# Graph layer and attention block on one core: when one-hots are made, which tiles are summed behind the last table, how block numbers are read, when weights are loaded

**Trace summary.** How to read it: one execution, slowest core, us unless ns; L and a number is a source line. 1 busy time by engine, 2 the same in 40 slices (tenths; PEclk the granted TensorE clock), 3 DMA queues, 4 the chain that set the end, 5 groups by cost and what they waited for, 6 DMA issues and landing times.

```text
span 2140.1 us, 34094 instructions
## 1 busy us (share of the span) xinstructions
PE 2027.1 (95%) x12526; PEld 1893.6 (88%) x12526; DVE 1289.4 (60%) x2391; ACT 702.3 (33%) x1011; POOL 977.4 (46%) x893
## 2 busy tenths in 40 slices
PE   6999999867799999999999999999999999999997
PEld 5777677326799999999999999999999999999995
DVE  5786665654555655555665655556556555555565
ACT  2113333431333333333333333333333333333342
POOL 2555554740444434444444445444444444444444
PEclk9999999558899999999999999999999999999999
DMA  4456775670122111211122111211121111211121
GB/s 150 144 189 233 245 247 158 188 263 21 68 75 91 67 63 63 82 63 63 63 85 80 66 63 63 82 63 63 63 99 66 66 63 65 79 63 63 49 85 43
DMA packets 51063, 208.65 MB, mean 97 GB/s; under 512 B 6172, under 2 KB 10300, under 8 KB 35778
## 3 DMA queue, kind: packets, MB, share of 16 engines
q1 hardware_dynamic: 37730, 164.42, 21.1%
q0 software_dynamic: 13280, 43.53, 6.7%
HBM read 184.83 MB, written 23.09 MB: 97 GB/s over the span
## 4 chain that ended last, share of the span: by engine, by line
PE 80%; DVE 5%; POOL 5%; DMA 4%; issue 3%; ACT 2%; SPq 0%; DVEq 0%; POOLq 0%; ACTq 0%
PE ps L1168 23%; PE ps L1170 23%; PE ps L1169 23%; PE ps L1370 5%; PE ps L1423 3%; POOL tile_val L490 3%; DMA msg<-h_table,row_i 2%; POOL msg L507 2%; PE ps L1241 1%; ACT wr_h L580 1%; PE ps L1242 1%; DVE wr_l L766 1%; DMA wr_raw<-in_w_rel_t 1%; DVE msg_l L766 1%; DMA w_raw<-in_w 0%
## 5 line engine op out<-in xcount | busy, mean ns | idle before, releaser
L1168 PE MATMUL ps<-z_h,w_h 128*128 128x314 f32 x2048 | 641.0, 313 | 3.8 <-DVE acc L1025 3.8
L1170 PE MATMUL ps<-z_h,w_l 128*128 128x314 f32 x2048 | 630.0, 308 | 0.0
L1169 PE MATMUL ps<-z_l,w_h 128*128 128x314 f32 x2048 | 627.6, 306 | 0.0
L515 POOL TENSOR_TENSOR w_l<-w_raw,w_h 128x512 fp32r<-128x512 f32 x256 | 335.1, 1337 | 224.3 <-ACT w_h L580 220.2
L1168 PEld LDWEIGHTS ps<-z_h,w_h 128*128 128x128 f32 x2048 | 386.3, 189 | 5.8 <-DVE acc L1025 3.9
L1169 PEld LDWEIGHTS ps<-z_l,w_h 128*128 128x128 f32 x2048 | 387.2, 189 | 0.2
L1170 PEld LDWEIGHTS ps<-z_h,w_l 128*128 128x128 f32 x2048 | 385.8, 188 | 0.0
L542 POOL TENSOR_TENSOR prob<-prob,srec 125x400 f32<-125x400 f32 x160 | 136.8, 855 | 486.1 <-DVE srec L1048 486.1
L1025 DVE TENSOR_TENSOR acc<-acc,ps 128x314 f32<-128x314 f32 x512 | 239.3, 478 | 124.5 <-PE ps L1170 124.4
L675 ACT ACTIVATE prob<-prob 125x400 f32<-125x400 f32 x160 | 86.0, 537 | 528.0 <-DVE prob L1044 528.0
L559 POOL TENSOR_TENSOR zacc<-zacc,zsq 128x628 f32<-128x628 f32 x128 | 197.6, 1544 | 134.5 <-ACT zsq L700 134.5
(11 more groups left out here) (225 smaller groups left out, 3474.1 us busy)
## 6 DMA issues: line engine op xcount, KB each, us to landing
w_raw<-in_wz_w SPq DMA_DIRECT2D x64, 1024.0 KB, 4.8
wq_raw<-in_wq_t SPq DMA_DIRECT2D x32, 1024.0 KB, 6.7
h_table<-hout SPq DMA_DIRECT2D x80, 250.0 KB
wr_raw<-in_w_rel_t SPq DMA_DIRECT2D x17, 1024.0 KB, 9.9
brow<-bqk_rows SPq DMA_DIRECT2D x32, 195.3 KB
wkv<-in_w_kv SPq DMA_DIRECT2D x4, 1024.0 KB
brel<-in_b_rel SPq DMA_DIRECT2D x16, 250.0 KB
msg<-h_table,row_i POOLq DMA_INDIRECT x166, 5.7
```

The source lines that it names most:

```text
L515: pool.tensor_tensor(w1_l[f][:, h, :], w1_raw[:, h, :], w1_h[f][:, h, :].bitcast(F32), ALU.subtract).then_inc(S["w1_lo"], 1)
L1168: pe.matmul(dst, lh, rh, start=start, stop=False)
L1169: pe.matmul(dst, lh, rl, start=False, stop=False)
L1170: return pe.matmul(dst, ll, rh, start=False, stop=stop)
```

**Timings so far.**

| what | before |
|---|---|
| time, median of 3 runs (lowest to highest) | 2145.01 us (2142.06 to 2145.45) |
| the profiled execution: its own time, and its span | 2141.84 us, 2140.1 us |
| TensorE (PE) matmuls busy | 2027.1 us, 95% |
| VectorE (DVE) busy | 1289.4 us, 60% |
| GpSimd (POOL) busy | 977.4 us, 46% |
| granted TensorE clock, 300 to 350 us | 0.97 |
| granted TensorE clock, 350 to 400 us | 0.82 |
| granted TensorE clock, 400 to 450 us | 0.57 |
| granted TensorE clock, 450 to 500 us | 0.59 |
| PE busy in these 50 us, in the same order | 46.45, 43.81, 41.85, 28.31 us |

**Computes.**

```python
h_self = input @ W_self.T + b_self
H_all = jnp.einsum('rod,nd->rno', W_rel, input) + b_rel[:, None, :]      # 16 tables, 625 x 512
msg_to_heads = H_all[rel, tails]                                         # first direction, 10000 rows
msg_to_tails = H_all[rel + R, heads]                                     # second direction, 10000 rows
agg = jax.ops.segment_sum(msg_to_heads, heads, num_segments=N) + jax.ops.segment_sum(msg_to_tails, tails, num_segments=N)
return jax.nn.relu(h_self + agg)
```

```python
x = x + _L0_gnn_ref(_layernorm(x, axis=-1), src, dst, edge_type_8, ...)
x = x + _L0_ffn_ref(_layernorm(x, axis=-1)[None], ...)[0]
```

**Patch.** The one-hots of a sort step are made two table blocks ahead of the step instead of one, in four buffers instead of three; the tile one-hots move to space held by earlier scratch, and so wait for it. The sort begins at block 13 instead of 11. Of the 83 tiles of the first direction 67 are spread over the table blocks 45 to 78, and the last 16 are summed behind block 79; VectorE splits 8 of those 16 before it drains block 79 and 8 after. TensorE reads the block numbers of 28 tiles at once instead of 8. The loads of the next stage's weights (wkv, wq, w1) wait until ScalarE has taken its part of all 166 tiles, instead of waiting for the sum of tile 158.

```diff
-SK = 3
+SK = 4
@@
-    tile_hot = early.put("tile_hot", [EP, SK, SB, MC])
+    tile_hot = Shelf(msg_at).put("tile_hot", [EP, SK, SB, MC])
+    assert SK * SB * MC <= (2 * NB + 1) * MT
@@
-    SORT_AT = [2 * NB + 1 + q * (6 * NB - 1) // SQ for q in range(SQ)]
-    FIRST_AT = R * NB + 4
-    TILES_AT = [FIRST_AT + t * (R2 * NB - FIRST_AT) // MD for t in range(MD)]
-
-    RL = 8
+    SORT_AT = [2 * NB + 3 + q * (6 * NB - 3) // SQ for q in range(SQ)]
+    FIRST_AT, LAST_AT = R * NB + 5, R2 * NB - 1
+    PARKED = MD - 2 * MR
+    TILES_AT = [FIRST_AT + t * (LAST_AT - FIRST_AT) // PARKED if t < PARKED else LAST_AT for t in range(MD)]
+
+    RL = 28
@@ SyncE
-        sp.wait_ge(S["seg_mm"], 2 * MD - MR)
+        sp.wait_ge(S["msg_hi"], 2 * MD)
         for kb in range(KB):
             sp.dma_start(wkv[:, kb, :], w_kv[:, kb, :]).then_inc(S["kv_in"], 16)
@@ VectorE, hots(q)
             if q == 0:
                 dve.wait_ge(S["consts"], 9)
+                dve.wait_ge(S["vals_ready"], 3)
@@ VectorE
         for n in range(NB + 1, 2 * NB):
+            for q in range(SQ):
+                if SORT_AT[q] == n + 2:
+                    hots(q)
             drain(n)
@@
             for n in range(NB * i, NB * (i + 1)):
                 for q in range(SQ):
-                    if SORT_AT[q] == n + 1:
+                    if SORT_AT[q] == n + 2:
                         hots(q)
-                for t in range(MD):
+                for t in range(MD - MR):
                     if TILES_AT[t] == n:
                         split_msg(t)
                 drain(n)
@@
-        for t in range(MD, 2 * MD):
+        for t in range(MD - MR, 2 * MD):
             if t == MD + MR:
                 lo_a1()
             split_msg(t)
```

**After the run.** About level: a run takes 0.40% less time than it did.

| | before | after |
|---|---|---|
| median of 12 runs each (lowest to highest) | 2145.18 us (2142.06 to 2149.77) | 2137.14 us (2131.77 to 2140.76) |
| ratio after / before | | 0.9960, 95% interval 0.9950 to 0.9971 |
| the profiled execution: its own time, and its span | 2141.84 us, 2140.1 us | 2136.16 us, 2134.4 us |
| granted TensorE clock, mean of the profiled execution | 0.962 | 0.962 |

The kernel is 0.40% (6 to 11 us) faster. Of the 5.7 us between the two profiled executions 3.8 lie ahead of the row in which VectorE finishes the sums, which begins at 475.38 us before and at 471.62 us after; the other 1.9 lie behind it, where no line was changed.

The account below looks back on a forecast made before the run. The change was taken to act between about 60 and 475 us, where TensorE builds sixteen tables and sums messages GpSimd gathers. Terms -8.3 + 6 - 3 - 2 = -7.3 gave 2138 us, between 2129 and 2146.

Parts of the forecast that it names:

- Late loads: End of the gathers: with weight loads held back, the last message arrives 8.3 us earlier; the weights' delay should be hidden.
- Parking: Behind the last table: TensorE needs about 14 us for sixteen tiles worth 7.4 us; charged 6 us.
- the last eight gathers: Behind the last table: 0.95 us each and more, 3.70 us to land, beginning only as VectorE's splits free buffers.
- 6 us by which parking ends the last table earlier: Last table: ends some 6 us earlier, buying little because only sixteen gathers can run before TensorE frees buffers.
- Sort: In the sort: at most 4.3 us of TensorE's waiting is lost; 3 us credited.
- Register reads: Fewer register reads: credited with 2 us, a guess that no row carries.
- The strongest way to be slower: Half-idle parked run drops TensorE's clock; sixty own-weight matmuls take twice 14 us, giving 2152 us; slower 0.10.

**Why the prediction was right, and which of its terms were off.**

**The main cause.** Holding the weight loads back until all messages are split is the part that makes up the measured gain; the rest of the change holds a gain (the sort) and a loss (the parking) that cancel. With that line alone the kernel took 2138.89 us against 2144.78 us (ratio 0.9965, 0.9950 to 0.9981); with everything but that line it took 2144.95 us (ratio 1.0003, 0.9992 to 1.0013). The whole change has ratio 0.9960 (0.9950 to 0.9971). The mechanism is in the traces: a gather issued between 400 and 445 us lands in 3.7 us (median), but the last one on the chain took 12.04, 11.10 and 11.13 us in the three traces in which 6 MB of weights were issued from 3.5 us ahead of it until just behind it, and 4.45, 4.15 and 4.23 us in the three in which they were issued when the messages had been split. While it was in flight the 16 DMA engines were busy for 0.99 of the time before the change and for 0.48 after it. Behind the last message only the place of the loads was changed, and from the row in which VectorE finishes the sums to the end all six traces take 1663 to 1666 us, so the 7 us go to the end.

The Trainium skill, page "DMA: Bandwidth & Descriptors", section "Issuing engines are not separate DMA queues", says that transfers started by SyncE, ScalarE or GpSimd all run on the same 16 DMA engines and interleave. By that page the last gather shares its engines with the loads although GpSimd issued it and SyncE issued them; the landings of 11 to 12 against 4 us agree.

**The forecast, term by term.** 2138 us were forecast, between 2129 and 2146; measured were 2137.14 us. The sum was -8.3 (loads) + 6 (parking) - 3 (sort) - 2 (register reads). By the runs the loads gave 6 to 8 us, the parking cost 4 to 5, the sort gave 4.5 and the rest 1 to 2.5. The signs and the largest term were right; that the sum came within 1 us is partly luck, as the errors offset each other.

- *Late loads, -8.3 us.* The mechanism was right and the size near: alone they gave 5.9 us by the medians and 7.5 us by the ratio (4 to 11), and with the loads put back early in the changed kernel 7.8 us were lost (2144.95 against 2137.14 us). That the later arrival of the weights is hidden also held: they were issued at 468.76 us, the products with them began at 510.05 us, and no wait for them shows.
- *Parking, +6 us.* The sign and the mechanism were right, the steps were mis-sized. The sixteen parked tiles kept TensorE for 18.4 us (329.71 to 348.08), not 14. The forecast let the last eight gathers land in 3.70 us; the last five of them took 6.5 to 7.2 us, with the store of the last table in flight beside them. Four of the eight also held GpSimd for 1.28 to 1.35 us instead of 0.95, and the granted clock was 0.64 between 340 and 348 us; what each of these cost was not measured apart. Yet the time lost is nearer 5 us: without the parking, and with all the rest, the kernel took 2131.71 us, 5.4 us less than the changed one (4.3 us by the ratios). The forecast's 6 us by which parking ends the last table earlier came out at 5.2 (its drain begins at 333.66 us, without the parking at 338.85), and this did buy little, as forecast: the wait for the store behind it ended 8.6 us after that drain began, without the parking 6.0 us, so the second direction's gathers began only 2.5 us earlier, and after sixteen of them GpSimd stood still for 11.53 us, until TensorE had come through the parked tiles, the own-weight blocks and the key product. Without the parking that pause is gone and the seventeenth gather is 9.0 us earlier, of which 4 to 5 us reach the end.
- *Sort, -3 us out of "at most 4.3".* The bound was wrong and the term too small: it came from a view of waits that began at 90 us, while TensorE's waits in the sort begin near 60 us and come to 8.3 us; 2.4 us are left after the change. Alone, the sort's part gave 4.5 us (2140.09 against 2144.78 us, ratio 0.9979, 0.9970 to 0.9989).
- *Register reads, -2 us.* The forecast called this a guess, and no run settles it. The kernel without the parking has the late loads, the sort, the fewer reads and the first tile one block later, and is 12.9 us faster than before by the ratio (10 to 16) and 13.1 by the medians; the first two alone make 7.5 + 4.5 = 12.0 us by the ratios and 5.9 + 4.7 = 10.6 by the medians. What is left for the reads and the later first tile together is 0.9 to 2.5 us, less than the intervals; neither was run alone, so the worth of each stays open.

**The strongest way to be slower** was a fall of TensorE's clock in the half-idle parked run that would carry through the own-weight blocks and cost 14 us. The clock did fall: the granted clock was 0.64 between 340 and 348 us, after TensorE had been busy for 6.68 of the 10 us before. But of the sixty own-weight matmuls only the first three were long (0.63, 0.63 and 0.45 us); from 349.22 us on they took 0.39 us, and the granted clock from 348 to 362 us was 0.96. So the fall came and did not last into these blocks.

**What the experiments corrected in the reading of the result.** From the two traces, in which TensorE took up the second direction 3.7 us later after the change, everything but the late loads was expected to cost 4 us. Timed, with the loads early and all else changed, it cost nothing (ratio 1.0003). Shifts of 3 to 4 us between two single executions are within what the same code does: with the late loads alone, a kernel equal to the one before up to 456 us, the second direction began 4.3 us later than in the trace of before.

**What to carry to other kernels.**

A bulk load that nobody needs soon is best issued behind the last small transfer that the critical path waits for, also when another engine issues that one; the row to look at is the landing time of the last few small transfers against their median. Work moved behind a stage's last step to let that step end earlier pays only if what the earlier end starts can run on: here the gathers could go only sixteen tiles far before they needed buffers from the engine that had been given the moved work. Bounds from a view of waits hold only for the window asked for, so the window should cover the whole stage.

**What was not expected of the hardware.**

- GpSimd's instruction for an indirect gather took 0.94 to 0.95 us where VectorE had gaps, and 1.28 to 1.35 us where VectorE's splits followed each other without a gap (328 to 335 us and from 374 us on in the changed kernel). The Trainium skill, page "DMA: Bandwidth & Descriptors", section "SWDGE vs HWDGE vs iDMA", says that GpSimd writes its descriptors into SBUF state from which VectorE locks it out in its 2-port mode. That the splits, which are TENSOR_TENSOR rows, or the one-hots between them run in that mode no run here shows, so why the instructions are longer stays open.
- The same code, run twice, differed by 3 to 4 us in the table stage alone, with the granted clock between 185 and 230 us at 0.96 in one execution and 0.89 in the other, behind the waits for the first gathered tiles. So a single trace of each kernel couldn't place a gain of 0.2%, while 10 timed runs against 25 showed it (ratio 0.9979, 0.9970 to 0.9989).
